# Feed-forward of the second layer: rows quantised three batches ahead, rounding constant on ScalarE, last batch in halves on VectorE

## Chip, core and metric

The kernel runs on one NeuronCore of a Trainium2 chip. The metric is the time of one execution on the device in microseconds. Its engines are named TensorE (PE, with its weight loads as PEld), VectorE (DVE), ScalarE (ACT), GpSimd (POOL) and SyncE (SP); each takes its instructions in the order of the program, and they meet at semaphores.

## What is computed

Two transformer layers on x of 8 batches x 256 rows x 128 columns. Only the feed-forward of the second layer bears on the change; everything ahead of it (attention, experts and the second layer's windowed attention) stays as it is.

```python
def fp4_quant_dequant(x):                 # blocks of 16 along the last dim
    scale = jnp.maximum(jnp.max(jnp.abs(xb), axis=-1, keepdims=True) / 6.0, 1e-12)
    idx = jnp.searchsorted(_MID, jnp.abs(xb / scale))
    q = _GRID[idx] * jnp.sign(xb / scale) * scale
...
h = _layernorm(x, axis=-1) * (1 + cb) + sb
gate = fp4_linear(h, w_gate)              # 128 -> 352; both operands quantised
y = fp4_linear(h, w_up)
u = jax.nn.silu(gate) * y
x = x + gb * fp4_linear(u, w_down)        # 352 -> 128
```

## The kernel before, in words

The second layer (`second_layer`) keeps all of x in SBUF, as two tiles of 128 rows per batch. Its program on each engine is a loop over batches b = -1 to 7 with eight slots k each (`slot(b, k, par)`), a software pipeline of the attention: VectorE's softmax shift (L1121 maximum, L1123 subtraction), ScalarE's exponential (L1284), TensorE's transposes (L1391), ScalarE's copy of them (L1236), TensorE's values (L1407), then combination of heads, output projection, gating (`gate_y`, L1137) and GpSimd's addition to x (`add_attention`, L1022). Behind the slots stands the feed-forward, a loop over the eight batches on each engine.

For a batch the feed-forward does this. VectorE makes statistics of the rows (`statistics`, L163 and L168), GpSimd the reciprocal deviation (`ff_rstd`, L177 to L182), ScalarE normalises into `fxn` (`normalise`, L1249), GpSimd modulates into h (`modulate`, L1028, L1029; h lies in the tensor that the profile calls w). VectorE quantises h to four bits with the object `qx` of class `Quantiser`, 256 elements per partition, in eight steps: block maximum (L2136), scale (L2138), reciprocal (L2140), v = h / scale (L2142), exponent bits of v (L2146, an integer `and`), rounding constant from them (L2148), sum (L2150), difference `grid` (L2152). GpSimd multiplies the grid by the scale (`rescale_x`, L2157, into `hq`). TensorE transposes (`turn_x`, L1439), ScalarE copies (`move_x`, L1265), TensorE multiplies by gate and up weights (`gate_up`, L1450), ScalarE takes Silu (`silu`, L1270), VectorE forms u (`product`, L1157) and quantises it with `qu` in the same eight steps on 704 elements. GpSimd rescales (`rescale_u`, L2157), TensorE transposes and projects (`down`, L1461, L1470) with ScalarE's copies between (`move_u`, L1274, L1275), VectorE gates (`gate_ffn`, L1162, into the one buffer `fyg`), GpSimd adds to x (`add_ffn`, L1042), and SyncE stores the batch.

The order in VectorE's loop is written by hand: in the iteration of batch b the eight steps of x of batch b + 2 alternate with the eight of u of batch b, so that no step directly follows the one whose result it reads. There is one scale buffer in each quantiser, so the next maximum waits until GpSimd has rescaled (`wait(chain.eng, self.done, i)`). The x quantisation of batch 0 stands in the slots of attention batch 7, four steps at k = 0 and four at k = 4, and that of batch 1 directly behind the slots. Each bank of PSUM and each of u, `uq`, `hq`, `fyg` exists once and is guarded by a semaphore.

## Time and profile before

| | |
|---|---|
| median of three runs (lowest, highest) | 554.58 us (552.97, 556.09) |
| the profiled execution, its span | 551.9 us, 550.1 us |
| PE busy, PEld busy | 410.6 us (75%), 304.1 us (55%) |
| DVE busy | 380.5 us (69%) |
| POOL, ACT busy | 300.9 us (55%), 260.5 us (47%) |
| mean granted TensorE clock | 0.884 of full speed |

The span runs from the first instruction to the last; the device time holds 1.8 us more. Shares are averages over stages with different limits, so the last 86 us have to be read for themselves. Lines L... are those of this kernel. In a row of the timeline a bracket gives how long the engine had stood idle before it, and for whom.

### The profile page before, as it was taken

The page shows a single profiled execution, that of the slowest core. Times are in us where ns is not written, and L with a number is a line of the kernel's source. Part 1 is how long each engine was busy: PE and PEld are TensorE (multiplying, and loading weights), DVE is VectorE, ACT ScalarE, POOL GpSimd, SP SyncE. Part 2 cuts the span into 40 slices and gives each one's busy share as a digit, 9 for nine tenths or more (in the row PEclk, how much of TensorE's full clock was granted, in tenths as well). Part 3 has the DMA queues.
Part 4 walks back from the last instruction along what each step waited for, and adds up shares of the span by engine and source line. Part 5 has one row for each costly group of instructions (what it writes and reads, how often), then busy time and mean ns, then how long its engine had stood idle before and what let it go on. Part 6 is the DMA issues. An engine that isn't in the chain of part 4 may idle for free. (4 is left out here: it accounts for less than half of the span.)

```text
span 550.1 us, 13850 instructions
## 1 busy us (share of the span) xinstructions
PE 410.6 (75%) x5066; PEld 304.1 (55%) x5066; DVE 380.5 (69%) x921; ACT 260.5 (47%) x547; POOL 300.9 (55%) x557
## 2 busy tenths in 40 slices
PE   4756989999877512899999528888888877675763
PEld 4334556666545511799999404555565554453542
DVE  3246476777876688368776326588888789899972
ACT  1134566656554213566655304666676677332210
POOL 2685477666523622776763366466777224547332
PEclk9978999999997555799999756999999999898985
DMA  7695000000000420133343100000000000000000
GB/s 203 232 330 225 3 1 4 1 0 1 3 2 2 154 76 12 58 87 77 84 73 59 39 10 14 17 21 22 16 10 18 3 1 1 2 10 11 20 19 20
DMA packets 22156, 26.71 MB, mean 49 GB/s; under 512 B 3296, under 2 KB 17520, under 8 KB 21712
## 3 DMA queue, kind: packets, MB, share of 16 engines
q1 hardware_dynamic: 18512, 20.54, 11.5%
q0 software_dynamic: 2496, 5.12, 4.5%
q8 instruction: 37, 0.61, 0.5%
q10 hardware_dynamic: 1088, 0.26, 0.2%
q14 instruction: 23, 0.19, 0.1%
HBM read 17.73 MB, written 8.18 MB: 47 GB/s over the span
## 5 line engine op out<-in xcount | busy, mean ns | idle before, releaser
L1723 POOL DMA_INDIRECT e_rows_in<-modulated_rows,e_token_i x46 | 49.5, 1077 | 36.6 <-DVE e_token_i L1842 20.4
L1121 DVE TENSOR_REDUCE b_nmax<-b_gu 128x4 f32<-128x512 f32 x64 | 43.4, 679 | 19.4 <-PE b_gu L1382 19.4
L1284 ACT ACTIVATE b_prob<-b_prob 128x512 f32<-128x512 f32 x64 | 40.5, 633 | 31.7 <-DVE b_prob L1123 31.6
L1960 ACT ACTIVATE e_hid<-e_H,b1T 128x256 f32<-128x256 f32 x92 | 36.1, 477 | 29.5 <-PE e_H L2054 29.5
L1236 ACT COPY b_pT<-b_T 128x512 f32<-128x512 f32 x64 | 37.3, 583 | 25.5 <-PE b_T L1391 25.4
L1391 PE MATMUL b_T<-con,b_prob 128*128 128x128 f32 x256 | 41.5, 286 | 10.5 <-ACT b_pT L1236 10.5
L1391 PEld LDWEIGHTS b_T<-con,b_prob 128*128 128x128 f32 x256 | 29.7, 145 | 32.3 <-issue 16.4
L509 POOL COPY a_V<-a_vtok 32x128 f32<-32x128 f32 (+1 forms) x128 | 36.9, 288 | 18.5 <-ACT a_gz L712 13.4
L1123 DVE TENSOR_TENSOR b_prob<-b_gu,b_nmax 128x512 f32<-128x512 f32 x64 | 44.3, 692 | 2.2
L741 ACT ACTIVATE a_prob<-a_prob 128x512 f32<-128x512 f32 x48 | 30.3, 631 | 27.0 <-DVE a_prob L593 26.6
L1602 POOL DMA_INDIRECT pair_rows<-expert_rows,place x32 | 33.9, 1058 | 14.0 <-issue 7.3
L591 DVE TENSOR_REDUCE a_nmax<-a_S 128x8 f32<-128x512 f32 x48 | 32.6, 679 | 10.7 <-PE a_S L849 10.7
L593 DVE TENSOR_TENSOR a_prob<-a_S,a_nmax 128x512 f32<-128x512 f32 x48 | 33.2, 691 | 6.7 <-PE a_T L869 3.2
L731 ACT COPY a_pT<-a_T 128x512 f32<-128x512 f32 x48 | 28.1, 585 | 19.8 <-PE a_T L869 19.4
L869 PE MATMUL a_T<-con,a_prob 128*128 128x128 f32 x192 | 30.8, 284 | 3.3 <-ACT a_pT L731 2.3
L1450 PE MATMUL b_gu<-b_wguT,b_hqT 128*128 128x352 f32 x64 | 27.6, 587 | 2.9 <-ACT b_hqT L1265 1.9
L1373 PE MATMUL b_gu<-maskb,identb 128*128 128x512 bf16 x64 | 24.8, 410 | 6.5 <-DVE b_prob L1123 6.3
L2065 PE MATMUL e_Y<-e_w,e_hid 128*128 128x128 f32 x240 | 29.1, 275 | 0.0
L869 PEld LDWEIGHTS a_T<-con,a_prob 128*128 128x128 f32 x192 | 21.5, 143 | 13.2 <-issue 7.1
L2065 PEld LDWEIGHTS e_Y<-e_w,e_hid 128*128 128x128 f32 x240 | 27.9, 192 | 0.0
L1382 PE MATMUL b_gu<-b_Kz,b_KQ 32*64 32x512 f32 x256 | 19.5, 667 | 10.6 <-POOL b_Kz L1015 10.6
L1015 POOL TENSOR_SCALAR b_Kz<-b_KQ,con 128x256 f32<-128x256 f32 x32 | 15.1, 489 | 19.7 <-ACT b_KQ L1223 19.6
(358 smaller groups left out, 1128.9 us busy)
## 6 DMA issues: line engine op xcount, KB each, us to landing
expert_rows<-e_y SPq DMA_DIRECT2D x23, 128.0 KB, 1.8
rows<-modulation SPq DMA_DIRECT2D x1, 2048.0 KB, 9.9
w<-in_L_ffn_W SPq DMA_DIRECT2D x1, 2048.0 KB, 15.5
expert_rows<-w SPq DMA_DIRECT2D x1, 2048.0 KB, 7.0
gates<-modulation SPq DMA_DIRECT2D x2, 512.0 KB, 4.8
e_rows<-modulation SPq DMA_DIRECT2D x1, 1024.0 KB, 4.7
out<-x SPq DMA_DIRECT2D x8, 128.0 KB, 1.8
x<-in_L_attn_x SPq DMA_DIRECT2D x1, 896.0 KB, 9.0
```

The lines of the kernel that those rows point to most:

```text
L509: last = nc.gpsimd.tensor_copy(V[par][row:row + W, windows[0]::J, :, 9 * r:9 * r + 8], src[:, 0:len(windows), :, r, :])
L593: nc.vector.tensor_tensor(prob[:, r, :].rearrange("p (h k) -> p h k", h=8), s3, mx.unsqueeze(2).to_broadcast([P, 8, 64]), ALU.subtract).th ...
L869: last = nc.tensor.transpose(bankT[:, P * i:P * i + P], prob[:, r, P * i:P * i + P], ident)
L1121: link(nc.vector.tensor_reduce(mx, s3, AX, ALU.max))
L1123: nc.vector.tensor_tensor(prob[:, p, :].rearrange("p (h k) -> p h k", h=4), s3, mx.unsqueeze(2).to_broadcast([P, 4, KW]), ALU.subtract).th ...
L1236: nc.scalar.copy(pT[:, u, :], bankT[:]).then_inc(s_pT, 1)
L1284: nc.scalar.activation(prob[:, k % 4, :], prob[:, k % 4, :], ACT.Exp).then_inc(s_prob, 1)
L1391: last = nc.tensor.transpose(bankT[:, P * i:P * i + P], prob[:, r, P * i:P * i + P], ident)
L1602: nc.gpsimd.indirect_dma_start(m["pair_rows"][:, k, t, :], None, m["row_dram"], bass.IndirectOffsetOnAxis(m["place"][:, k, t:t + 1], 0), b ...
L1723: nc.gpsimd.indirect_dma_start(rows_in[j % NX][:, t, :], None, m["h_dram"], bass.IndirectOffsetOnAxis(token_i[:, 2 * j + t:2 * j + t + 1], 0),
L1960: nc.scalar.activation(hid[j % 2][:, c, :], bankH[2 * (j % 2) + c // 2][:, SLOTS * (c % 2):SLOTS * (c % 2) + SLOTS], ACT.Gelu_apprx_tanh, ...
L2065: last = nc.tensor.matmul(bankY[j % 2][:, C * t:C * t + C], hid[j % 2][:, c, P * t:P * t + P], m["w2"][:, HC * j + c, :] if j < E else w2s ...
```

## The change

The feed-forward's quantisers become objects of a new class, `FourBit`, with five scale steps and two snap steps on VectorE and one step, `spacing`, on ScalarE between them: a Relu with scale 1.5 * 2^22 and bias -1.5 * 2^22, which is added back in the snaps' scalar_tensor_tensor. Each has two scale buffers. Rows are quantised three batches ahead (`AHEAD_X = 3`): batches 0 and 1 in the slots of attention batches 6 and 7, batch 2 behind them, batch b + 3 in iteration b. Gating and addition to x come one iteration later (`gate_ffn(b - 2)`, `add_ffn(b - 2)`). GpSimd normalises and modulates, mostly in the slots; `fxn` is gone and `hq` has two buffers. On TensorE the transposes of u (`turn_u`) are parted from the projection (`down`) and put ahead of `gate_up`. The last batch is rescaled, transposed, projected, gated and added in two halves of 128 rows, on VectorE instead of GpSimd.

```diff
+class FourBit:
...
+    def scale(self, k, i, eng, src3):
...
+        if k == 0:
+            wait(eng, self.done, i - 1)
+            wait(eng, self.chain, at)
+            self.mark(v.tensor_reduce(sc, src3, AX, ALU.max, apply_absolute_value=True))
...
+        else:
+            wait(eng, self.rounded, i)
+            self.mark(v.tensor_scalar(self.mag[:].bitcast(I32), self.v[:].bitcast(I32), EXPONENT, None, ALU.bitwise_and))
+
+    def spacing(self, act, i, low):
+
+        act.wait_ge(self.chain, self.MARKS * i + 5)
+        self.nc.scalar.activation(self.mag[:], self.mag[:], ACT.Relu, bias=low, scale=ROUND).then_inc(self.relu, 1)
+
+    def snap(self, k, i, eng):
+        v = self.nc.vector
+        if k == 0:
+            eng.wait_ge(self.relu, self.first(i))
+            self.mark(v.scalar_tensor_tensor(self.sum[:], self.mag[:], ROUND, self.v[:], ALU.add, ALU.add))
+        else:
+            wait(eng, self.done, i)
+            eng.wait_ge(self.chain, self.MARKS * i + 6)
+            v.scalar_tensor_tensor(self.grid[:], self.sum[:], ROUND, self.mag[:], ALU.subtract, ALU.subtract).then_inc(self.rounded, 1)
...
+    MODULATE = {(B - 3, 7): 0, (B - 2, 1): 1, (B - 2, 4): 2, (B - 2, 6): 3, (B - 1, 1): 4}
...
             def modulate(b):
 
-                pool.wait_ge(s_fxn, b + 1)
+                pool.wait_ge(m["s_ff_rstd"], b + 1)
                 hb = h[:, T * b:T * b + T, :]
-                link(nc.gpsimd.tensor_tensor(hb, fxn[:], rows[:, 2, b, :].unsqueeze(1).to_broadcast([P, T, C]), ALU.mult))
+                for t in range(T):
+                    at = T * b + t
+                    last = nc.gpsimd.tensor_scalar(h[:, at, :], x[:, at, :], m["ff_rstd"][:, at:at + 1], m["ff_shift"][:, at:at + 1],
+                                                   ALU.mult, ALU.add)
+                link(last)
+                link(nc.gpsimd.tensor_tensor(hb, hb, rows[:, 2, b, :].unsqueeze(1).to_broadcast([P, T, C]), ALU.mult))
...
-            rescale_x(1)
+            modulate(5)
+            rescale_x(2)
             for b in range(B):
-                if b == 0:
-                    modulate(3)
                 if b == 1:
                     add_attention(B - 1)
-                if has(b, 0, B - 2):
-                    rescale_x(b + 2)
-                rescale_u(b)
+                if b + AHEAD_X < B:
+                    rescale_x(b + AHEAD_X)
+                if b < LASTB:
+                    rescale_u(b)
                 if b == 0:
                     add_attention(B - 2)
...
+                if b in (1, 2):
+                    ff_rstd(nc, pool, m, B - 3 + b)
+                    modulate(B - 3 + b)
+                if b > 1:
+                    add_ffn(b - 2)
+            add_ffn(B - 2)
...
+            def finish_half(t):
+                dve.wait_ge(s_y, B + t)
+                if t == 0:
+                    dve.wait_ge(s_x, B)
+                bank = (bankY[:, 0:C], bankX[1][:, 0:C])[t]
+                link(nc.vector.tensor_tensor(fyg[:, t, :], bank, rows[:, 3, LASTB, :], ALU.mult))
...
             def slot(b, k, par):
-                if b == LASTB and k in (0, 4):
-                    for i in range(k, k + 4):
-                        step_x(i, 0)
+                if b >= B - 2 and k == 0:
+                    for i in range(5):
+                        scale_x(i, b - (B - 2))
+                if b >= B - 2 and k == 4:
+                    for i in range(2):
+                        qx.snap(i, b - (B - 2), dve)
...
-            move_u(B - 1)
+            for t in range(T):
+                move_half(t)
...
             for b in range(B):
+                if b > 0:
+                    turn_u(b - 1)
                 if b + 1 < B:
                     gate_up(b + 1)
                 if b > 0:
                     down(b - 1)
-                if b + 2 < B:
-                    turn_x(b + 2)
                 if b == 0:
                     job(B - 1, "CT")
                     pe.wait_ge(read["Y"], B - 1)
                     job(B - 1, "Y")
-            down(B - 1)
+                if b + 2 < B:
+                    turn_x(b + 2)
```

On VectorE, the end of the iteration of batch 4 stands thus before, from the exponent steps on (qx is the quantiser of rows, qu that of u; w in the last row is u):

```order
L2146 TENSOR_SCALAR qx_mag<-qx_v 128x256
L2146 TENSOR_SCALAR qu_mag<-qu_v 128x704
L2148 TENSOR_SCALAR qx_mag<-qx_mag 128x256
L2148 TENSOR_SCALAR qu_mag<-qu_mag 128x704
L2150 TENSOR_TENSOR qx_sum<-qx_v,qx_mag 128x256
L2150 TENSOR_TENSOR qu_sum<-qu_v,qu_mag 128x704
L2152 TENSOR_TENSOR qx_grid<-qx_sum,qx_mag 128x256
L2152 TENSOR_TENSOR qu_grid<-qu_sum,qu_mag 128x704
L1162 TENSOR_TENSOR b_fyg<-b_J,rows 128x256
L1157 TENSOR_TENSOR w<-b_gu,b_sg 128x704
```

And now, in the same iteration:

```order
L959 TENSOR_SCALAR qx_mag<-qx_v 128x256
L959 TENSOR_SCALAR qu_mag<-qu_v 128x704
L1243 TENSOR_TENSOR b_fyg<-b_J,rows 128x256
L970 SCALAR_TENSOR_TENSOR qx_sum<-qx_mag,qx_v 128x256
L974 SCALAR_TENSOR_TENSOR qx_grid<-qx_sum,qx_mag 128x256
L970 SCALAR_TENSOR_TENSOR qu_sum<-qu_mag,qu_v 128x704
L974 SCALAR_TENSOR_TENSOR qu_grid<-qu_sum,qu_mag 128x704
L1215 TENSOR_TENSOR w<-b_gu,b_sg 128x704
```

The two constants are gone, the gating (now of batch 2) stands ahead of the sums, and the sum and the difference of one quantiser follow each other.

On TensorE an iteration of the loop over batches reads thus before (b_gu is the gate and up product, b_O and b_J with w the transposes of u, b_J with b_wdT the down projection, b_T the transposes of hq):

```order
L1450 MATMUL b_gu<-b_wguT,b_hqT 128x352 x4
L1461 MATMUL b_O<-con,w 128x128 x4
L1461 MATMUL b_J<-con,w 96x128 x2
L1470 MATMUL b_J<-b_wdT,b_uT 128x128 x6
L1439 MATMUL b_T<-con,b_hq 128x128 x2
```

And now:

```order
L1551 MATMUL b_O<-con,w 128x128 x4
L1551 MATMUL b_J<-con,w 96x128 x2
L1540 MATMUL b_gu<-b_wguT,b_hqT 128x352 x4
L1580 MATMUL b_J<-b_wdT,b_uT 128x128 x6
L1529 MATMUL b_T<-con,w 128x128 x2
```

The transposes of u stand ahead of the gate and up product of the next batch.

On GpSimd, the iteration of batch 2 (with the row statistics and the modulation of batch 7) reads now as follows; before, the addition L1042 stood directly behind ff_shift, and two modulating operations behind it:

```order
L978 TENSOR_TENSOR w<-qx_grid,qx_sc 128x256
L978 TENSOR_TENSOR w<-qu_grid,qu_sc 128x704
L177 TENSOR_SCALAR ff_veps<-ff_mv 128x2
L178 TENSOR_SCALAR ff_veps<-ff_mv 128x2
L180 TENSOR_TENSOR ff_rstd<-ff_veps,mhalf 128x2
L182 TENSOR_TENSOR ff_shift<-ff_rstd,ff_veps 128x2
L1090 TENSOR_SCALAR w<-x,ff_rstd,ff_shift 128x128 x2
L1093 TENSOR_TENSOR w<-w,rows 128x256
L1094 TENSOR_TENSOR w<-w,rows 128x256
L1107 TENSOR_TENSOR x<-x,b_fyg 128x256
```

The addition to x is now the last of ten.

## Rows read from the trace of the kernel before

**Rows 1.** Windows: busy microseconds of each engine, clock, DMA, feed-forward of layer 2.

```profile
464.00:550.00 86.00, 55.05 (x308) 38.54 (x307) 68.37 (x148) 22.36 (x48) 38.58 (x45) 0.83 0.05 13
```

**Rows 2.** Timeline of VectorE (start, us, instruction), products L1157 that begin periods.

```profile
466.60 0.89 DVE L1157 TENSOR_TENSOR w<-b_gu,b_sg 128x704 f32<-128x704 f32 x1
...
487.53 0.88 DVE L1157 TENSOR_TENSOR w<-b_gu,b_sg 128x704 f32<-128x704 f32 x1
...
506.94 0.87 DVE L1157 TENSOR_TENSOR w<-b_gu,b_sg 128x704 f32<-128x704 f32 x1
...
515.87 0.88 DVE L1157 TENSOR_TENSOR w<-b_gu,b_sg 128x704 f32<-128x704 f32 x1
...
523.69 0.88 DVE L1157 TENSOR_TENSOR w<-b_gu,b_sg 128x704 f32<-128x704 f32 x1
...
532.77 0.88 DVE L1157 TENSOR_TENSOR w<-b_gu,b_sg 128x704 f32<-128x704 f32 x1
```

**Rows 3.** Timeline of VectorE inside period P5.

```profile
517.24 0.89 DVE L2136 TENSOR_REDUCE qu_sc<-w 128x44 f32<-128x704 f32 x1 [0.17 <-POOL w L2157]
...
519.01 0.88 DVE L2142 SCALAR_TENSOR_TENSOR qu_v<-w,qu_rs 128x704 f32<-128x704 f32 x1
519.80 0.28 DVE L2146 TENSOR_SCALAR qx_mag<-qx_v 128x256 int32<-128x256 int32 x1
...
520.44 0.28 DVE L2148 TENSOR_SCALAR qx_mag<-qx_mag 128x256 f32<-128x256 f32 x1
...
521.08 0.41 DVE L2150 TENSOR_TENSOR qx_sum<-qx_v,qx_mag 128x256 f32<-128x256 f32 x1
521.41 0.88 DVE L2150 TENSOR_TENSOR qu_sum<-qu_v,qu_mag 128x704 f32<-128x704 f32 x1
```

**Rows 4.** Timelines: GpSimd's modulation, then VectorE's bitwise step beside it.

```profile
501.29 1.37 POOL L1028 TENSOR_TENSOR w<-b_fxn,rows 128x256 f32<-128x256 f32 x1
...
502.00 0.81 DVE L2146 TENSOR_SCALAR qx_mag<-qx_v 128x256 int32<-128x256 int32 x1
```

**Rows 5.** Timelines around P1: GpSimd's addition, VectorE's gating and statistics.

```profile
477.92 0.72 POOL L1022 TENSOR_TENSOR x<-x,b_yg 128x256 f32<-128x256 f32 x1
...
479.16 0.42 DVE L1137 TENSOR_TENSOR b_yg<-b_J,rows 128x256 f32<-128x256 f32 x1 [1.91 <-PE b_J L1367]
...
482.72 0.48 DVE L163 BATCH_NORM_STATS2 ff_stats<-x 128x6 f32<-128x128 f32 x2
```

**Rows 6.** Timeline of GpSimd in P3.

```profile
497.41 1.38 POOL L2157 TENSOR_TENSOR w<-qu_grid,qu_sc 128x704 f32<-128x704 f32 x1
...
500.42 0.91 POOL L1042 TENSOR_TENSOR x<-x,b_fyg 128x256 f32<-128x256 f32 x1
```

**Rows 7.** Timeline of TensorE, two gate and up products; then a window.

```profile
516.90 2.60 PE L1450 MATMUL b_gu<-b_wguT,b_hqT 128*128 128x352 f32 x8 [0.61 <-DVE w L1157]
...
524.87 4.32 PE L1450 MATMUL b_gu<-b_wguT,b_hqT 128*128 128x352 f32 x8 [0.46 <-ACT b_hqT L1265]
...
524.00:527.00 3.00, 2.54 (x6) 1.55 (x7) 2.10 (x5) 0.37 (x1) 1.94 (x2) 0.65 0.04 11
```

**Rows 8.** Timeline of VectorE at the start of attention batch 7.

```profile
447.17 0.42 DVE L2136 TENSOR_REDUCE qx_sc<-w 128x16 f32<-128x256 f32 x1 [1.27 <-POOL w L1029]
...
448.46 0.68 DVE L1121 TENSOR_REDUCE b_nmax<-b_gu 128x4 f32<-128x512 f32 x1
```

**Rows 9.** Groups by shape, ScalarE from 464 us (busy, mean ns, idle before).

```profile
L1270 ACT ACTIVATE b_sg<-b_gu 128x704 f32<-128x704 f32 x8 | 6.1, 758 | 23.3 <-PE b_gu L1450 23.3
```

**Rows 10.** Timeline of VectorE in P6, two waits.

```profile
525.36 0.89 DVE L2136 TENSOR_REDUCE qu_sc<-w 128x44 f32<-128x704 f32 x1 [0.79 <-POOL w L2157]
...
532.43 0.42 DVE L1162 TENSOR_TENSOR b_fyg<-b_J,rows 128x256 f32<-128x256 f32 x1 [1.53 <-PE b_J L1470]
```

**Rows 11.** Timelines of TensorE and VectorE in the tail.

```profile
543.29 2.93 PE L1470 MATMUL b_J<-b_wdT,b_uT 128*128 128x128 f32 x12 [0.94 <-ACT b_uT L1275]
...
546.26 0.42 DVE L1162 TENSOR_TENSOR b_fyg<-b_J,rows 128x256 f32<-128x256 f32 x1 [6.70 <-PE b_J L1470]
```

More of the change, by code:

```diff
@@ L922, in _, with __init__, sb, mark @@
             run(pe, NU, slot, lambda: None)
+class FourBit:
+    MARKS = 6
+    def __init__(self, nc, ctx, name, n, relu, first):
+        def sb(s, shape):
+            return ctx.enter_context(nc.sbuf_tensor(f"{name}_{s}", shape, F32))
+        self.nc, self.n, self.relu, self.first = nc, n, relu, first
+        self.sc, self.rs = sb("sc", [P, 2, n // 16]), sb("rs", [P, n // 16])
+        self.v, self.mag, self.sum, self.grid = (sb(s, [P, n]) for s in ("v", "mag", "sum", "grid"))
+        self.rounded, self.done, self.chain = (ctx.enter_context(nc.semaphore(f"{name}_{s}")) for s in ("rounded", "quantised", "chain"))
+    def mark(self, ins):
+        ins.then_inc(self.chain, 1)
+    def scale(self, k, i, eng, src3):
+        v, sc, at = self.nc.vector, self.sc[:, i % 2], self.MARKS * i
+        if k > 0:
+            eng.wait_ge(self.chain, at + k)
+        if k == 0:
+            wait(eng, self.done, i - 1)
+            wait(eng, self.chain, at)
+            self.mark(v.tensor_reduce(sc, src3, AX, ALU.max, apply_absolute_value=True))
+        elif k == 1:
+            self.mark(v.tensor_scalar(sc, sc, 1.0 / 6.0, 1e-12, ALU.mult, ALU.max))
+        elif k == 2:
+            self.mark(v.reciprocal(self.rs[:], sc))
+        elif k == 3:
+            self.mark(v.scalar_tensor_tensor(self.v[:].rearrange("p (g k) -> p g k", k=16), src3, TIE,
+                                             self.rs[:].unsqueeze(2).to_broadcast([P, self.n // 16, 16]), ALU.mult, ALU.mult))
+        else:
[13 more added lines that the diff above has]
+            v.scalar_tensor_tensor(self.grid[:], self.sum[:], ROUND, self.mag[:], ALU.subtract, ALU.subtract).then_inc(self.rounded, 1)
+    def rescale(self, eng, v, i, out):
+        eng.wait_ge(self.rounded, i + 1)
+        v.tensor_tensor(out.rearrange("p (g k) -> p g k", k=16), self.grid[:].rearrange("p (g k) -> p g k", k=16),
+                        self.sc[:, i % 2].unsqueeze(2).to_broadcast([P, self.n // 16, 16]), ALU.mult).then_inc(self.done, 1)
@@ L1192, in _ @@
                     slot(b, k, b % 2)
-            for k in range(8):
-                step_x(k, 1)
+            for k in range(5):
+                scale_x(k, 2)
+            for k in range(2):
+                qx.snap(k, 2, dve)
             for b in range(B):
+                ahead = b + AHEAD_X < B
                 product(b)
@@ L1241, in read_o @@
                 nc.scalar.copy(OL[:], bankO[:]).then_inc(s_OL, 1)
-            def normalise(b):
-                act.wait_ge(m["s_ff_rstd"], b + 1)
-                wait(act, s_h, b)
-                for t in range(T):
-                    at = T * b + t
-                    last = nc.scalar.activation(fxn[:, t, :], x[:, at, :], ACT.Identity, bias=m["ff_shift"][:, at:at + 1],
-                                                scale=m["ff_rstd"][:, at:at + 1])
-                last.then_inc(s_fxn, 1)
             def move_weights(i):
@@ L1289, in slot @@
                         evacuate(b + db, (par + db) % 2, name)
-                if b == LASTB - 1 and k == 6:
-                    normalise(0)
+                if b >= B - 2 and k == 2:
+                    qx.spacing(act, b - (B - 2), low[:])
                 if b == LASTB:
@@ L1320, in _ @@
                     evacuate(B - 1, 1, "CT")
-                if b > 0:
-                    move_u(b - 1)
                 if b + 2 < B:
                     move_x(b + 2)
-                if b == 3:
-                    normalise(7)
-            move_u(B - 1)
+            for t in range(T):
+                move_half(t)
         @block.tensor
@@ L1451, in gate_up, with turn_u @@
                 last.then_inc(s_gu, 1)
-            def down(b):
+            def turn_u(b):
                 pe.wait_ge(qu.done, b + 1)
@@ L1462, in down, with turn_half, down_half @@
                 last.then_inc(s_uT, 1)
+            def turn_half(t):
+                pe.wait_ge(s_half, t + 1)
+                if t == 0:
+                    pe.wait_ge(s_uTe, LASTB)
+                for c, (at, w) in enumerate(FCH):
+                    last = nc.tensor.transpose(bankU[t][0:w, P * c:P * c + P], uq[:, FH * t + at:FH * t + at + w], ident)
+                last.then_inc(s_uT, 1)
+            def down_half(t):
+                pe.wait_ge(s_uTe, B + t)
+                if t == 0:
+                    pe.wait_ge(s_yg, LASTB)
+                bank = (bankY[:, 0:C], bankX[1][:, 0:C])[t]
+                for c, (at, w) in enumerate(FCH):
+                    last = nc.tensor.matmul(bank, uT[0:w, c, t, :], wdT[0:w, c, :], start=c == 0, stop=c == 2)
+                last.then_inc(s_y, 1)
+            def down(b):
                 pe.wait_ge(s_uTe, b + 1)
@@ L1525, in _ @@
                     job(B - 1, "Y")
-            down(B - 1)
+                if b + 2 < B:
+                    turn_x(b + 2)
+            for t in range(T):
+                turn_half(t)
+            for t in range(T):
+                down_half(t)
 def build(nc, io, out):
```

113 lines of the change are left out of this document (65 added, 48 removed).

## The prediction

> **What bounds the kernel now.** I read the windows first, then VectorE's timeline, then the waits of the other engines in the same stretch. From 464 us on only the feed-forward of layer 2 is left: 86 of the 550 us, and VectorE is busy for 68.4 of them, TensorE for 55.1, GpSimd for 38.6 [rows 1]. So VectorE's list of instructions sets the pace, and the few gaps in it are what else there is to win. The eight products u = gate x up (L1157) mark the periods: P0 and P1 take 20.93 us together, P2 and P3 19.41, P4 8.93, P5 7.82, P6 9.08, and 17.32 us pass from the last product to the end of the span [rows 2]. P5 is the cleanest: no statistics, no modulation beside it, one wait of 0.17 us (0.24 with its issue). The others are longer for reasons that can be named. In P1 VectorE stands 1.91 us before the gating L1137, put down to TensorE, and GpSimd's attention addition ends at 478.64, only half a microsecond before it [rows 5]. In P6 it waits 0.79 us for GpSimd's rescaling, since the next scale would overwrite the one being read, and 1.53 us for the down projection [rows 10]. In P0 to P4 GpSimd works beside it: its 128x256 operation took 1.37 us, and VectorE's bitwise step over 256 elements took 0.81 us where P5 shows 0.28 [rows 3, 4]. One instruction of the one engine stands until one of the other is over, about 0.53 us a meeting.
>
> **The change, part by part.**
>
> *Rounding constant to ScalarE.* One instruction leaves VectorE per quantisation. In P5 the pair (x and u) takes 520.44 to 521.08, 0.64 us [rows 3]; a u alone costs 0.56 (0.53 and a gap). The two tensor_tensor become scalar_tensor_tensor over two SBUF operands. The profile has that form in qu_v: 0.88 us for 704 elements, like qu_sum's 0.88 [rows 3]; I price them alike. The new order runs x sum, x grid, u sum, u grid, so each grid step follows its own sum directly; interleaved it did not. I put 0.12 us on each such pair, bounded by 0 and 0.2. The way over ScalarE: its 704-element Silu takes 0.758 us [rows 9]; with a bias from memory I take 0.85, bounds 0.76 and 1.0. With x and u both at work it is hidden: between the end of the u exponent step and u sum lie fyg (0.34), x sum and x grid (0.8). In a period with u alone only fyg covers it, and VectorE waits until 0.95 after the exponent step; that replaces 0.56 + 0.34. So a clean x-and-u period is 3.93 - 0.24 up to the exponent steps, 0.64 for them, 0.34 fyg, 2.28 for sums and grids (521.08 to 523.36) and 0.24 of exposed pairs: 7.2 us against 7.82. A clean u-only period is 6.76 before (9.08 less 0.79 and 1.53) and 6.8 after. The arithmetic moved away gains there nothing.
>
> The Trainium skill speaks against this part: "Vector Engine (DVE) Microarchitecture Reference", section 7, says that scalar_tensor_tensor with two sources in SBUF that are not bf16 halves throughput. By that rule two steps of 704 and two of 256 would add about 2.0 us per batch, some 15 us in all. The row of qu_v does not agree with it: 0.88 us, the time of the tensor_tensor.
>
> *Two scale buffers, later gating.* The scale no longer waits for the rescaling, and gating moves a period later, behind the exponent steps. Both waits of P6 go.
>
> *Rows three ahead.* The last x quantisation is in P4, so P5 is now u-only. In exchange batch 0's rows are quantised inside attention batch 6. Before, batch 7 began with a wait of 1.27 us and 1.29 us of scaling on the path (447.17 to 448.46) [rows 8], and four steps stood before its second half with a modulation beside them. Now batches 6 and 7 each open with five steps, 1.7 us, of which I take 0.9 as hidden (TensorE's scores are not ready when VectorE arrives), and the snaps fall where VectorE waits anyway. That is plus 0.8 in batch 6, minus 1.3 in batch 7's first half with one GpSimd meeting, minus 1 in its second, and plus 1 to 1.5 behind it, where the third quantisation meets the modulation and the new ScalarE step stands ahead of Silu. I take 0 for all until P0 starts, from -1 to +1.5.
>
> *Rescaling against sums.* GpSimd's rescaling of x used to start beside the last grid step; now x grid is followed by u sum and u grid, both over two SBUF operands. By [rows 4] one meeting costs VectorE 0.5 us: a new cost in each of P0 to P4, bounds 0 and 0.6. For the gated sums on GpSimd beside the small scaling steps I add 0.3 in P4 to P7.
>
> *GpSimd's order.* The normalisation of rows goes from ScalarE to GpSimd (two 128x128 tensor_scalar; I price each at half the 0.72 of the addition of 256 elements [rows 5]). Modulations within the feed-forward fall from five to two, and what GpSimd does before the ffn addition grows. Three waits must be followed. (1) gate_y(7) in P1 needs the attention addition of batch 6, which comes behind rescale_u(0): rescaling 1.38 [rows 6] and addition 0.72 [rows 5] end 2.25 us into P1, while the product ends at 0.87. A stall of 1.4 stays of the 1.91. (2) In P3 the gating of batch 1 overwrites fyg, and needs add_ffn(0), queued behind rescale_u(2), ff_rstd(7) and the whole modulation 7. Rescaling started at 497.41 and the statistics' chain behind it ended at 500.42, so 3.2 us into P3; then 0.7 for the two normalisations and three operations of the addition's size, at 0.75 to 0.8 with the gaps, make 6.3 (bounds 5.5 and 7.6), whereas VectorE arrives at 4.6. A new wait of 1.7. (3) In P2 no such wait: fyg is free.
>
> *TensorE's order.* turn_u now goes ahead of gate_up, so the next product hangs on the previous u: rescaling done at 1.5 to 1.8 into the period, transposes 0.9 (an estimate: under half of the tail's 2.5 for transposes and copies, below), gate_up, Silu 0.8. gate_up took 2.60 us at the upper clock level and 4.32 us at 524.87, where the granted clock was 0.65 after an idle stretch [rows 7]. The product is free at 6.1 or at 7.8. The periods P0 to P3 are longer than both; P4 to P6 are not longer than the second. I add 0.2 to 0.5 there for half of them being at the lower level (1.2 GHz).
>
> *The tail.* Before: grid ends 6.4 after the product, at 539.2, rescaling 1.39, transposes and copies 2.5, down 2.93, gating at 546.26, addition, and 2.6 of store [rows 11]. After: grid ends 7.1 (with the ScalarE wait and 0.3); two halves on VectorE 0.5 each, the second hidden; the first half's transposes and copies 1.4, so 9.1; both downs 2.93 give 12.1 at the lower clock; gating and addition of the last half 0.7, store 2.6: 15.4 against 17.32.
>
> **The sum.** Start 0. P0: 7.2 with a gating in fyg's place, 0.4 for a wait for TensorE, 0.75 for the combination of heads, 0.5 for one meeting, and 0.15: 9.0. P1: 2.3 until gate_y starts, 3.2 from there to the exponent steps (it includes the gating's 0.33), 0.75 for statistics (0.48 and the aggregation behind them [rows 5]), 0.64, 2.52 and one meeting of 0.5: 9.9; both together 18.9 from 20.93. P2: 7.2 + 0.75 + 1.5 for three meetings = 9.4. P3: 6.3 + 0.4 + 2.5 + 0.5 = 9.7; together 19.1 from 19.41. P4: 7.2 + 0.5 + 0.3 = 8.0 from 8.93. P5: 6.8 + 0.5 = 7.3 from 7.82. P6: 7.2 from 9.08. Tail 15.4 from 17.32. The gains are 2.0, 0.3, 0.95, 0.5, 1.9 and 1.9: 7.6 us. The profiled execution took 551.9 (span 550.1); the median of the runs is 554.58, 2.7 more, from 552.97 to 556.09. 554.6 less 7.6 is **547.0 us**.
>
> **The rivals.** (a) Larger gain: GpSimd slips between the sums without holding VectorE (2.5 us less over five periods), the P3 wait falls short by its own missing collisions (1.5), and TensorE stays at the upper level (1). For it: beside the PSUM-reading product the rescaling never stretched. Against: [rows 4]. It gives 554.6 - 12.5 = 542. Chance 0.2. (b) The loop u grid, rescaling, transposes, gate_up, Silu takes over, since TensorE idles 1.5 us or more in each period and meets every gate_up at the lower level: P4 to P6 take 8 to 8.7, together 2.5 more: 549.5. For it: 4.32 us after an idle stretch. Against: a late gate_up closes the next gap. Chance 0.12. (c) No change: the added quantisation in batch 6 is not repaid in batch 7 (1.5), and stalls (1) and (2) with their meetings eat another 5: 553.5. Chance 0.08. (d) Slower: the scalar_tensor_tensor over two full tensors runs at half rate, where qu_v's second operand is a broadcast one. Per batch 1.5 (u) and 0.5 (x) come on, 14 us with the tail, less the 7.6: 561. From 0.5 us more per sum or grid step it decides. Against: qu_v reads 704 full elements and has the pace of the others. Chance 0.05. The forecast keeps 0.55.
>
> **From these to the numbers.** The range 541 to 551.5 takes in the forecast with its bounds, (a) and (b), and leaves about 2 in 10 outside. A change of 0.5%, 2.8 us, is what a measurement of this kernel can tell from none. Faster by more: (a), (b) and nearly all of the forecast, 0.86; within: (c) and a rest, 0.09; slower 0.05.
>
> **What would show it.** In the changed profile: qu_sum and qu_grid at 0.88 (step one; 1.6 would be (d)); a wait before VectorE's u sum in P5 to P7 of some 0.5 us for ScalarE; a wait before fyg in P3 of 1 to 2 us for GpSimd's addition; one before gate_y(7) of about 1.4; u sum or u grid, or the gap before it, longer by 0.5 in P0 to P4; P6 without a wait for the down projection; last gating about 12 us after the last product. Wrong would make it: attention batches 6 and 7 longer by more than 1.5 us together, or products that wait for Silu in more than three periods.

## The result and the profile after

| | before | after |
|---|---|---|
| median of 13 runs each (lowest, highest) | 553.44 us (550.72, 556.09) | 547.32 us (544.24, 551.71) |
| ratio after / before, 95% interval | | 0.988 [0.986, 0.990] |
| span of the profiled execution, its time | 550.1, 551.9 | 546.0, 547.9 |
| from the first product (P0) to the end of the span | 83.5 | 76.0 |

The kernel became 1.2% faster; 547.0 us was forecast. The medians differ by 6.1 us, where the forecast had a gain of 7.6, and the two profiled spans by only 4.1. The code ahead of the change is the same in both, but the profiled execution of after came 2.34 us later to the head combination of attention batch 5 (431.17 against 428.83 us, `b_rec`). From there to the end it took 114.8 us against 121.3: 6.4 less, which agrees with the medians. One of the four runs of e8 below (550.76 us) fell in a slower state and is left out of its median and ratio.

The window over the feed-forward of after, with the columns of [rows 1] (busy time and count of PE, PEld, DVE, ACT, POOL, then clock, DMA, GB/s):

```profile
464.00:546.00 82.00, 53.74 (x313) 39.83 (x311) 66.17 (x135) 29.80 (x57) 35.00 (x46) 0.84 0.05 14
```

VectorE is still the busiest, with little idle time behind the first product. Its groups from P0 on say which steps it was (busy us, mean ns of one, idle ahead and releaser):

```profile
L974 DVE SCALAR_TENSOR_TENSOR qu_grid<-qu_sum,qu_mag 128x704 f32<-128x704 f32 x8 | 8.4, 1045 | 0.8
L970 DVE SCALAR_TENSOR_TENSOR qu_sum<-qu_mag,qu_v 128x704 f32<-128x704 f32 x8 | 7.1, 893 | 1.9 <-ACT qu_mag L964 1.9
L955 DVE SCALAR_TENSOR_TENSOR qu_v<-w,qu_rs 128x704 f32<-128x704 f32 x8 | 7.1, 884 | 0.1
L1243 DVE TENSOR_TENSOR b_fyg<-b_J,rows 128x256 f32<-128x256 f32 x7 | 2.9, 418 | 3.1 <-POOL x L1107 3.1
...
L1233 DVE TENSOR_TENSOR b_fyg<-b_J,rows 128x128 f32<-128x128 f32 x1 | 0.3, 291 | 2.5 <-PE b_J L1569 2.5
```

The waits with a releaser there (1.9 for ScalarE in all, 3.1 for GpSimd, 2.5 in the tail) and 1.45 before the attention gating L1195, put down to GpSimd's addition, are the larger ones that are left. The mean of u grid is 1045 ns where u sum has 893: some grid steps are stretched, and the timeline of P0 and P5 shows which.

```profile
477.84 1.19 DVE L974 SCALAR_TENSOR_TENSOR qu_grid<-qu_sum,qu_mag 128x704 f32<-128x704 f32 x1
...
520.41 0.53 DVE L959 TENSOR_SCALAR qu_mag<-qu_v 128x704 int32<-128x704 int32 x1
520.86 0.42 DVE L1243 TENSOR_TENSOR b_fyg<-b_J,rows 128x256 f32<-128x256 f32 x1
521.89 0.89 DVE L970 SCALAR_TENSOR_TENSOR qu_sum<-qu_mag,qu_v 128x704 f32<-128x704 f32 x1 [0.61 <-ACT qu_mag L964]
522.88 0.89 DVE L974 SCALAR_TENSOR_TENSOR qu_grid<-qu_sum,qu_mag 128x704 f32<-128x704 f32 x1
```

In P5 rows are no longer quantised, and GpSimd runs nothing beside u's sum and grid: they take 0.89 each, and ScalarE's step shows as a wait of 0.61. In P0 u grid took 1.19 beside GpSimd's rescaling of rows (477.14 to 478.28), while u sum, which that rescaling met as well, kept 0.89.

The longest wait is in P3. VectorE's timeline, then GpSimd's:

```profile
498.08 0.88 DVE L1215 TENSOR_TENSOR w<-b_gu,b_sg 128x704 f32<-128x704 f32 x1
...
501.00 0.88 DVE L955 SCALAR_TENSOR_TENSOR qu_v<-w,qu_rs 128x704 f32<-128x704 f32 x1
...
501.99 0.52 DVE L959 TENSOR_SCALAR qu_mag<-qu_v 128x704 int32<-128x704 int32 x1
505.66 0.42 DVE L1243 TENSOR_TENSOR b_fyg<-b_J,rows 128x256 f32<-128x256 f32 x1 [3.14 <-POOL x L1107]
```

```profile
498.30 1.39 POOL L978 TENSOR_TENSOR w<-qu_grid,qu_sc 128x704 f32<-128x704 f32 x1 [0.89 <-DVE qu_grid L974]
499.77 0.24 POOL L177 TENSOR_SCALAR ff_veps<-ff_mv 128x2 f32<-128x2 f32 x1
500.08 0.22 POOL L178 TENSOR_SCALAR ff_veps<-ff_mv 128x2 f32<-128x2 f32 x1
500.38 0.71 POOL L180 TENSOR_TENSOR ff_rstd<-ff_veps,mhalf 128x2 f32<-128x2 f32 x1
501.17 0.76 POOL L182 TENSOR_TENSOR ff_shift<-ff_rstd,ff_veps 128x2 f32<-128x2 f32 x1
502.04 1.23 POOL L1090 TENSOR_SCALAR w<-x,ff_rstd,ff_shift 128x128 f32<-128x128 f32 x2
503.35 0.72 POOL L1093 TENSOR_TENSOR w<-w,rows 128x256 f32<-128x256 f32 x1
504.15 0.72 POOL L1094 TENSOR_TENSOR w<-w,rows 128x256 f32<-128x256 f32 x1
504.83 0.72 POOL L1107 TENSOR_TENSOR x<-x,b_fyg 128x256 f32<-128x256 f32 x1
```

The addition is the last of a queue that goes on without a wait from 498.30, and ends at 505.55. VectorE is there at 502.5.

Last, the tail, timelines of TensorE and VectorE; it answers to [rows 11]:

```profile
540.11 1.65 PE L1569 MATMUL b_J<-b_wdT,b_uT 128*128 128x128 f32 x6
...
541.56 1.49 PE L1569 MATMUL b_T<-b_wdT,b_uT 128*128 128x128 f32 x6
...
541.80 0.29 DVE L1233 TENSOR_TENSOR b_fyg<-b_J,rows 128x128 f32<-128x128 f32 x1 [2.50 <-PE b_J L1569]
542.20 0.29 DVE L1236 TENSOR_TENSOR x<-x,b_fyg 128x128 f32<-128x128 f32 x1
543.08 0.29 DVE L1233 TENSOR_TENSOR b_fyg<-b_T,rows 128x128 f32<-128x128 f32 x1 [0.59 <-PE b_T L1569]
```

The last gating begins 12.35 us after the last product (530.73), where it was 13.49 before, and only 0.29 + 0.29 us of work follow it.

The periods between products, with those of before and the forecast:

| | P0 | P1 | P2 | P3 | P4 | P5 | P6 | tail | from P0 |
|---|---|---|---|---|---|---|---|---|---|
| before | 9.78 | 11.15 | 9.70 | 9.71 | 8.93 | 7.82 | 9.08 | 17.33 | 83.5 |
| forecast | 9.0 | 9.9 | 9.4 | 9.7 | 8.0 | 7.3 | 7.2 | 15.4 | 75.9 |
| after | 8.99 | 10.03 | 9.10 | 10.81 | 7.76 | 7.04 | 7.04 | 15.27 | 76.0 |

Of the 7.5 us, P6 and the tail gave about 2.05 each, P0 and P1 together 1.9, P4 1.2 and P5 0.8. P2 and P3 together became 0.5 us longer, where 0.3 shorter was forecast.

### The profile page after: what moved, and what is told of

Read it like the earlier page. It is cut to its first block and busy times, and to the rows that moved or that the text cites. A ratio compares the mean times of both kernels' runs of the same rounds, so it can differ in the third digit from the quotient of the medians.

```text
span 546.0 us, 13864 instructions
## 1 busy us (share of the span) xinstructions
PE 409.1 (75%) x5066; PEld 305.1 (56%) x5066; DVE 379.4 (69%) x910; ACT 265.0 (49%) x549; POOL 304.1 (56%) x572
## 5 line engine op out<-in xcount | busy, mean ns | idle before, releaser
L1540 PE MATMUL b_gu<-b_wguT,b_hqT 128*128 128x352 f32 x64 | 24.9, 541 | 1.1 <-DVE b_prob L1181 1.1
```

## The experiments

My theory was the forecast's own list: independent prices that add up. Its rivals: the tail's clock or the loop through Silu hides what an edit saves, and waits that are removed come back elsewhere. All runs are variants of the kernel after. Since the executions differ by some us ahead of the change, I compare the stretch from P0, and within it P0 to P4 together (46.69 us in after), which the clock in the tail does not touch. These stretches come from one profiled execution for each kernel. Where an edit does not touch P0 to P4 they took 46.70 us (e7) and 46.95 (e4, where a product waited 0.22 for Silu in P4), so differences of about 0.3 us there say nothing. The ratios rest on 4 runs for each variant (3 in e8), 10 for e4 and e5, 6 for e9 and e10, against runs of before beside them (medians 554.78 for e1 to e4, 554.11 for e5 to e8, 553.83 for e9 and e10). The intervals of e1, e2, e3, e6, e7 and e8 overlap or touch that of after, 0.986 to 0.990, so what these edits do is read from the stretches and not shown by the times.

| run | median us | ratio to before, 95% | P0 to P4 | tail | from P0 |
|---|---|---|---|---|---|
| e1, addition first | 544.34 | 0.983 [0.978, 0.988] | 44.59 | 14.96 | 74.0 |
| e2, attention addition first | 546.61 | 0.987 [0.981, 0.992] | 45.94 | 13.52 | 73.7 |
| e3, constant on VectorE | 547.87 | 0.990 [0.984, 0.995] | 48.91 | 15.06 | 78.0 |
| e4, whole last batch | 550.89 | 0.994 [0.991, 0.998] | 46.95 | 17.67 | 78.8 |
| e5, gate_up first | 551.85 | 0.998 [0.994, 1.002] | 50.55 | 14.85 | 82.7 |
| e6, u rescaled first | 547.91 | 0.988 [0.983, 0.993] | 46.47 | 13.54 | 74.4 |
| e7, modulation later | 546.04 | 0.987 [0.981, 0.992] | 46.70 | 15.24 | 76.0 |
| e8, snaps interleaved | 543.61 | 0.980 [0.973, 0.986] | 45.69 | 13.97 | 74.1 |
| e9, e1 + e2 + e6 + e7 | 542.29 | 0.978 [0.975, 0.981] | 43.76 | 14.84 | 72.6 |
| e10, e1 + e2 + e7 + e8 | 541.28 | 0.976 [0.974, 0.978] | 43.23 | 13.82 | 70.8 |

**e1.** GpSimd adds the feed-forward's result before it modulates.

```diff
+                if b > 1:
+                    add_ffn(b - 2)
                 if b in (1, 2):
                     ff_rstd(nc, pool, m, B - 3 + b)
                     modulate(B - 3 + b)
-                if b > 1:
-                    add_ffn(b - 2)
```

> GpSimd adds the ffn result of batch b - 2 directly behind the rescaling of u, ahead of the statistics and the modulation of batches 6 and 7; nothing else changes. Theory: VectorE's wait of 3.14 us before the gating in P3 (changed kernel) is the queue in front of this addition, so it goes and P3 falls from 10.81 to 8 to 8.8 us (its work is 7.6, meetings with the modulation come back, up to 1). Rival: TensorE and Silu are the next limit in P3 (Silu was over at 505.46, 7.4 us after the product that began P3 at 498.08), then P3 cannot fall below 7.5 and other periods move by less than 0.3. Second rival: the wait only moves to P4, which then grows from 7.76 by as much as P3 loses. Whole: 2 to 2.8 us below the changed kernel, about 545.

P3 fell from 10.81 to 8.45, and the wait is gone, in P4 too (GpSimd, then VectorE):

```profile
494.69 1.38 POOL L978 TENSOR_TENSOR w<-qu_grid,qu_sc 128x704 f32<-128x704 f32 x1 [0.89 <-DVE qu_grid L974]
496.04 0.72 POOL L1107 TENSOR_TENSOR x<-x,b_fyg 128x256 f32<-128x256 f32 x1
...
501.00 1.26 POOL L1094 TENSOR_TENSOR w<-w,rows 128x256 f32<-128x256 f32 x1
```

```profile
499.00 0.42 DVE L1243 TENSOR_TENSOR b_fyg<-b_J,rows 128x256 f32<-128x256 f32 x1
```

Of the 3.14 us, 2.36 came back as time in P3. The other 0.8 went into meetings: with VectorE no longer standing still beside the modulation, u sum took 1.41 and u grid 1.23 us in this period, and GpSimd's last modulating step 1.26 instead of 0.72. So the wait was on the path, and what it hid was worth a quarter of it. P4 grew by 0.29, so P0 to P4 are 2.10 shorter.

**e2.** The attention addition of batch 6 stands ahead of the rescalings of iteration 0.

```diff
-                if b == 1:
-                    add_attention(B - 1)
+                if b in (0, 1):
+                    add_attention(B - 2 + b)
                 if b + AHEAD_X < B:
                     rescale_x(b + AHEAD_X)
                 if b < LASTB:
                     rescale_u(b)
-                if b == 0:
-                    add_attention(B - 2)
```

> GpSimd adds the attention result of batch 6 ahead of the two rescalings of iteration 0, not behind them. Theory: the wait of 1.45 us before the gating of batch 7 in P1 is for this addition alone, so it goes and P1 falls from 10.03 to about 8.6. Rival: behind it the output projection of TensorE ends late (before, the wait was put down to TensorE), then some of it stays, with TensorE as the one waited for; in the changed kernel that product began at 477.87 and took 0.68, so it was over 1.1 us before the product on VectorE began, and I expect none. Second rival: P2 must then wait for Silu, since gate_up of 4.79 us at the lower clock ended at 486.67, 7.7 us after the product: P1 cannot fall below about 8.5. Whole: about 1.3 us below the changed kernel.

The wait of 1.45 before gate_y is gone and P1 fell by 1.49, but P0 grew by 0.50: the addition now stands beside the exponent step of u, which took 1.07 us instead of 0.52 (GpSimd, then VectorE).

```profile
475.15 0.73 POOL L1082 TENSOR_TENSOR x<-x,b_yg 128x256 f32<-128x256 f32 x1 [4.54 <-DVE b_yg L1193]
```

```profile
475.18 1.07 DVE L959 TENSOR_SCALAR qu_mag<-qu_v 128x704 int32<-128x704 int32 x1
```

P4 grew by 0.26 for a product that waited for Silu, which makes 0.75 less in P0 to P4. e4, which leaves P4 as it is, has about the same growth there, so the edit itself is worth nearer to 1.0. The rest of the 2.4 from P0 is the tail, where TensorE ran mostly at its upper level. The windows over its last steps, e2 first, then after:

```profile
535.90:541.50 5.60, 3.89 (x24) 3.15 (x23) 3.29 (x8) 0.97 (x4) 0.72 (x1) 0.82 0.18 50
```

```profile
537.90:543.60 5.70, 4.95 (x21) 3.94 (x19) 2.30 (x8) 1.07 (x4) 0.72 (x1) 0.50 0.10 26
```

I take this for no effect of the edit: e9 holds it too and its tail took 14.84, while e6 and e8 do not and took 13.54 and 13.97. What decides the level there no run shows.

**e3.** The rounding constant is formed on VectorE again, in the order of after, as are tensor_tensor sums and differences.

```diff
-    def spacing(self, act, i, low):
+    def spacing(self, i, eng):
...
-        self.nc.scalar.activation(self.mag[:], self.mag[:], ACT.Relu, bias=low, scale=ROUND).then_inc(self.relu, 1)
+        self.mark(self.nc.vector.tensor_scalar(self.mag[:], self.mag[:], 1.0, ROUND, ALU.max, ALU.mult))
...
```

> The rounding constant goes back to VectorE (tensor_scalar with maximum and product, directly behind the exponent steps), sum and difference are tensor_tensor again, ScalarE's step is gone; all the rest of the change stays. Theory: sum and difference cost the same in both forms (0.88 to 0.89 for 704 elements). In P0 to P4 the constant costs VectorE 0.64 us less what the gaps in front of sums (0.1 a period) take: 0.4 to 0.6 longer each. In P5 to P7 the wait for ScalarE (0.6) goes and 0.56 comes: within 0.1. P3 has its 3.1 us wait and hides it: unchanged. Sum 1.6 to 2.4 us above the changed kernel, about 549. Rival: the scalar_tensor_tensor is dearer than it looks beside GpSimd, then periods P0 to P4 get no longer.

P0 to P6 took 62.9 us instead of 60.8: moving the constant away gained 2.1 us there in the profiled executions. By the device times it is less sure: the ratios 0.990 and 0.988 have overlapping intervals. It came from the periods with rows. P3, which I expected unchanged behind its wait, is part of it with 0.44. P5 and P6 together took 13.98 against 14.08, with one wait of 0.42 for Silu in them, so a u-only period gains nothing, as forecast.

**e4.** The last batch goes the old way: GpSimd rescales, one `turn_u`, `down`, gating and addition of 256 rows. The extract shows VectorE's part.

```diff
-            for t in range(T):
-                rescale_half(t)
             gate_ffn(B - 2)
-            for t in range(T):
-                finish_half(t)
+            gate_ffn(B - 1)
...
```

> The last batch is rescaled by GpSimd, transposed, projected, gated and added whole, as before the change; all the rest stays. Theory: the halves gain what prediction gave them, so from the last product to the end of the span it takes 17.3 to 17.9 us (before: 17.32, with 0.6 more for ScalarE's step and its gap less 0.56 for the constant) against 15.27: 2.0 to 2.6 us above the changed kernel. Rival: the gain of the tail came from the earlier gating of batch 6, not from the halves, then the tail takes under 16 us.

Tail 17.67 against 15.27, both with the down projections at TensorE's lower level (granted clock 0.50 from 540.0 to 547.2 here): the halves together with their work on VectorE are worth 2.4 us, a third of the whole gain. The run does not part the two. Its last gating:

```profile
547.18 0.42 DVE L1243 TENSOR_TENSOR b_fyg<-b_J,rows 128x256 f32<-128x256 f32 x1 [4.30 <-PE b_J L1576]
```

**e5.** TensorE multiplies gate and up of the next batch ahead of the transposes of u, as before the change.

```diff
-                if b > 0:
-                    turn_u(b - 1)
                 if b + 1 < B:
                     gate_up(b + 1)
                 if b > 0:
+                    turn_u(b - 1)
                     down(b - 1)
```

> On TensorE the transposes of u go back behind gate_up, all the rest of the change stays. Theory: ScalarE copies the transposed u ahead of its rounding step in the program, so the step for the next u waits for TensorE: gate_up starts after the product (0.9), takes 2.5 to 4.8, transposes 0.8 to 1.6, copies 0.85, so the step starts 5 to 8 us into a period instead of at 3.9 to 4.5. VectorE then waits for ScalarE before its sums, 0.5 to 3 us in each of P1, P2, P4 to P7: the whole is 6 to 14 us above the changed kernel. Rival: VectorE's own list covers it, since silu comes earlier; then it stays within 1 us and the reordering was not needed.

6.6 us longer from P0, nearly the whole gain. The waits stand before the sums, for ScalarE: 1.55 us in P2, 2.66 in P4, 1.37 in P6, and the largest of them in P5:

```profile
529.05 0.89 DVE L970 SCALAR_TENSOR_TENSOR qu_sum<-qu_mag,qu_v 128x704 f32<-128x704 f32 x1 [3.07 <-ACT qu_mag L964]
```

ScalarE's timeline in the same place, and TensorE's first entry there:

```profile
527.39 0.59 ACT L1359 COPY b_uT<-b_O 128x512 f32<-128x512 f32 x1 [7.07 <-PE b_J L1551]
527.87 0.37 ACT L1360 COPY b_uT<-b_J 96x256 f32<-96x256 f32 x1
528.13 0.89 ACT L964 ACTIVATE qu_mag<-qu_mag,b_low 128x704 f32<-128x704 f32 x1
```

```profile
522.40 4.30 PE L1540 MATMUL b_gu<-b_wguT,b_hqT 128*128 128x352 f32 x8 [2.49 <-DVE w L1215]
```

ScalarE takes 0.89 us for the step. It is late because the copies of transposed u stand ahead of it in its queue, and those waited 7.07 us for transposes that TensorE did only behind gate_up (ended 526.70), where in after they stand ahead of it. With the sums hanging on ScalarE, the new order on TensorE is a condition of the change and not a detail of it. My prediction named the new order's risk and not that it carried the rest.

**e6.** GpSimd rescales u ahead of the rows of batch b + 3.

```diff
-                if b + AHEAD_X < B:
-                    rescale_x(b + AHEAD_X)
                 if b < LASTB:
                     rescale_u(b)
+                if b + AHEAD_X < B:
+                    rescale_x(b + AHEAD_X)
```

> GpSimd rescales u before the rows of three batches ahead. Theory: the rows' rescaling, which met u sum and u grid (u grid 1.12 or 1.19 us instead of 0.89, GpSimd 1.14 instead of 0.62), now runs beside the product, that reads PSUM, so u grid takes 0.89 and P0 to P4 lose 0.2 to 0.3 each, 1.2 in all; but everything behind it on GpSimd comes 0.6 later, which lengthens the waits of P1 and P3 by 0.6 each if their queues include it. Then the whole stays within 0.5 of the changed kernel. Rival: the longer u grid is not this meeting, then it stays at 1.12.

```profile
L974 DVE SCALAR_TENSOR_TENSOR qu_grid<-qu_sum,qu_mag 128x704 f32<-128x704 f32 x8 | 7.1, 892 | 0.8
```

The meeting is gone from u grid (892 ns against 1045, 1.2 us in all), but P0 to P4 shortened by 0.22 only, which is within what two executions of the same code differ by. The wait before gate_y grew from 1.45 to 2.03, as expected; that before the gating in P3 stayed at 3.14, where 0.6 more was expected. So about half of the gain went into a longer wait, and the other half I have not traced.

**e7.** The modulation of batch 4 stands in slot 4 of attention batch 7 instead of slot 1, away from the scale steps of rows of batch 1.

```diff
-    MODULATE = {(B - 3, 7): 0, (B - 2, 1): 1, (B - 2, 4): 2, (B - 2, 6): 3, (B - 1, 1): 4}
+    MODULATE = {(B - 3, 7): 0, (B - 2, 1): 1, (B - 2, 4): 2, (B - 2, 6): 3, (B - 1, 4): 4}
```

> The modulation of batch 4 moves from slot 1 to slot 4 of attention batch 7 on GpSimd. Theory: beside it the fourth and fifth scale step took 0.94 and 0.70 us instead of 0.42 and 0.43, on the path ahead of the softmax of batch 7: that start comes 0.8 us earlier and the stretch from the last head combination of batch 5 to P0 falls from 38.8 to 38.0. Rival: those steps hide in the wait for TensorE's scores, then the stretch does not change. Second rival: the modulation meets the two snap steps in slot 4 instead, but there VectorE waited 0.57 for TensorE, so at most 0.3 of the gain is lost.

The same two scale steps, first in after and then in e7:

```profile
449.94 0.94 DVE L955 SCALAR_TENSOR_TENSOR qx_v<-w,qx_rs 128x256 f32<-128x256 f32 x1
450.91 0.70 DVE L959 TENSOR_SCALAR qx_mag<-qx_v 128x256 int32<-128x256 int32 x1
```

```profile
448.89 0.42 DVE L955 SCALAR_TENSOR_TENSOR qx_v<-w,qx_rs 128x256 f32<-128x256 f32 x1
449.35 0.29 DVE L959 TENSOR_SCALAR qx_mag<-qx_v 128x256 int32<-128x256 int32 x1
```

The two steps shrink by 0.93, and the interval of attention batch 7 from 16.91 to 15.94 us. Batch 6, which the edit does not touch, took 18.70 instead of 17.08 in this execution, with a dip of the clock in it, so by itself the run could not settle the sum; e9 and e10, which hold the same edit and had no dip, do (below).

**e8.** The snap steps of rows and u alternate: x sum, u sum, x grid, u grid.

```diff
-                if ahead:
-                    for k in range(2):
-                        qx.snap(k, b + AHEAD_X, dve)
-                for k in range(2):
-                    qu.snap(k, b, dve)
+                for k in range(2):
+                    if ahead:
+                        qx.snap(k, b + AHEAD_X, dve)
+                    qu.snap(k, b, dve)
```

> VectorE's order of the snaps becomes x sum, u sum, x grid, u grid instead of x sum, x grid, u sum, u grid. Theory: no step directly follows its own sum, which saves 0.1 to 0.2 us each; but u sum now comes 0.5 us earlier and must wait for ScalarE's step over 704 elements (it ended 1.9 us after the u exponent step began when the x step stood before it): in P2 to P4 about 0.3 of waiting, in P0 and P1 about 0.7. Rows' rescaling meets only u grid. Sum over P0 to P4 within 1 us of the changed kernel's 46.7. Rival: the meeting with GpSimd costs more than 0.3 and goes, then the sum falls by over 1.5 us.

P0 to P4 are 1.0 us shorter, at the edge of what was expected. u grid is back at 886 ns (one u sum was stretched instead, the mean of the sums is 942), and the gaps behind each sum are closed, for which u sum waits 0.3 to 0.4 us for ScalarE in three of the periods (P0, P1, P4). The wait before gate_y grew from 1.45 to 1.81. P5 took 7.71 because one product waited 0.91 for Silu.

**e9 and e10.** The single edits together.

> All four moves at once: GpSimd rescales u before the rows, adds the feed-forward's result before it modulates, adds attention batch 6 first, and the modulation of batch 4 stands later in the slots of attention batch 7. If each measured wait is a cost of its own, the stretch from P0 on takes 76.0 less 1.5 (wait in P1), less 2.4 (wait in P3, as in the run with the addition first) and less 0 to 0.8 (rescaling beside u grid): 71.4 to 72.2 us, and the median some 541 to 543 us, about 5 us under the changed kernel. Rival: the waits are partly one and the same slack; with them gone the loop rescaling, transposes, gate and up product, Silu sets the pace (about 7.5 to 8 us a period when the product runs at the lower clock level), new waits of VectorE for ScalarE's Silu appear in P0 to P4, and the stretch takes 73.5 us or more, the median 544 or more.

> The three moves without the order of the rescalings (addition before modulation, attention addition first, later modulation), with the snap steps of rows and u interleaved as in the run before, which let rescaling and u grid miss each other. By the separate costs: 76.0 less 1.5, less 2.4, less 0.9 to 1.5 (sum P0 to P4 with interleaving measured 45.7 against 46.7), plus 0 to 0.5 for waits of u sum for ScalarE: 70.6 to 72.1 us from P0 on, median 540 to 543. Rival as in the run beside it: the loop through Silu sets the pace, and because interleaving ends u grid no later but lets u sum wait for ScalarE 0.3 to 0.4 us a period, it gives no more than the other, 73.5 us or more.

Per window, from the head combination of attention batch 5 to that of 6, to that of 7, and from P0 on; e9 first, then e10:

```profile
429.70:446.78 17.08, 13.84 (x224) 9.61 (x224) 14.95 (x31) 11.66 (x22) 12.63 (x24) 1.00 0.00 1
446.78:462.75 15.97, 12.64 (x218) 8.47 (x218) 14.71 (x31) 11.50 (x24) 5.28 (x11) 1.00 0.01 2
467.55:540.10 72.55, 48.56 (x298) 36.61 (x298) 61.51 (x125) 25.49 (x50) 29.89 (x38) 0.88 0.05 15
```

```profile
434.05:451.12 17.07, 13.85 (x224) 9.61 (x224) 14.94 (x32) 11.67 (x22) 12.63 (x24) 1.00 0.00 1
451.12:467.08 15.96, 12.65 (x218) 8.47 (x218) 14.70 (x31) 11.52 (x24) 5.27 (x11) 1.00 0.01 2
471.88:542.70 70.82, 47.58 (x298) 35.81 (x298) 61.37 (x125) 25.64 (x50) 31.25 (x38) 0.88 0.06 16
```

Batch 7 takes 15.97 and 15.96 us against 16.91 in after, as it did in e7 (15.94): the 0.95 repeats. In P0 to P4, e10 saved 3.46 us where its parts had saved 2.10 + 0.75 + 1.00 = 3.85 singly, e9 2.93 of 2.10 + 0.75 + 0.22 = 3.07. So the waits are nearly independent costs, as far as one profiled execution of each can tell. e10's 70.82 from P0 is inside what adding foretold (70.6 to 72.1), but its tail is 1.45 shorter than that of after by the clock; with after's tail it would be 72.3, just outside. e9's 72.55 lies between that sum (71.4 to 72.2) and its rival (73.5 or more). The rival's mechanism did not come: no product waited for Silu in either. What e9 lost is a wait that moved: its statistics-and-modulation chain now delays the next block maximum, in P4. GpSimd's timeline, then VectorE's:

```profile
500.19 2.37 POOL L1090 TENSOR_SCALAR w<-x,ff_rstd,ff_shift 128x128 f32<-128x128 f32 x2
```

```profile
504.19 0.42 DVE L949 TENSOR_REDUCE qx_sc<-w 128x16 f32<-128x256 f32 x1 [1.16 <-POOL w L1094]
```

The two normalisations took 2.37 us instead of 0.88; beside them VectorE's timeline has the sum and grid of u back to back (500.35 to 502.23). e10 has no such wait. Both beat the changed kernel clearly; between the two the intervals overlap.

## Why the prediction came right, step by step

Nearly all the mechanisms named in it came, several at another size, and the 0.3 us between forecast and median flatters the sum. The gain was 6.1 us, not 7.6. The forecast subtracted 7.6 from 554.58, the median of three runs, and 13 runs of before gave 553.44. The waits and meetings that it named as signs are there, and neither sign of being wrong came: attention batches 6 and 7 took 33.99 us together against 34.11, and no product of P0 to P6 waited for Silu.

**Rounding constant and price of the sums: right.** u sum and u grid take 0.89 us where GpSimd runs nothing beside them, so rival (d) is refuted by the trace; the argument from qu_v held. The Trainium skill, "Vector Engine (DVE) Microarchitecture Reference", section 7, says that this form with two SBUF sources that are not bf16 loses half its throughput; the trace does not agree, with 0.89 us for the sum and 0.88 for e3's tensor_tensor over the same shape. ScalarE's step took 0.88 us where 0.85 was taken, and its wait in P5 to P7 is 0.61 where about 0.5 was foretold. e3 gives the part's worth: 2.1 us in the profiled stretch.

**Scale buffers, later gating, rows three ahead: right as far as the trace shows.** P6 has neither of its two waits (0.79 and 1.53 before) and fell from 9.08 to 7.04, about a quarter of the gain. No run takes these parts back one by one, so their single worth is argued from the waits and not shown. The 0.3 put on GpSimd's addition beside the small scaling steps came: the scale step of u took 0.51 us in P5, and 0.19 in the last period of e4.

**Tail: right,** 15.27 against 15.4, with the last gating 12.35 after the product; e4 shows that the last batch's new way is its cause, and rules out the earlier gating of batch 6. The steps were at TensorE's lower level, as the sum had it. At the upper one tails took 13.5 to 14.0 (e2, e6, e8, e10): this term can move by 1.5 us with the clock.

**TensorE's order: allowance too high, weight missed.** Of the "0.2 to 0.5" put on it in P5 and P6 nothing came in after: within P0 to P6 no product waits for Silu, so rival (b), with 8 to 8.7 us in P4 to P6, is out. Its mechanism exists at a smaller size, though: in the same stretch single products waited 0.19 to 0.30 us in e1, e2, e4 and e6, and P6 took 7.42 to 7.44 there. And e5 shows that without the new order 6.6 of the 7.5 us would be lost.

**The wait in P1: right,** 1.45 against 1.4. Its worth was not: e2 took it away and gained 0.75 to 1.0 net in P0 to P4, since the addition then met the exponent step in P0.

**The wait in P3: its place and cause right, its size off by 1.4,** the largest error: 3.14 against 1.7. The step that failed is the one that made GpSimd's queue end 6.3 us into the period. It ended at 7.5 (505.55 less 498.08), just inside the bound of 7.6. The statistics ended 3.85 into it instead of 3.2, ff_shift taking 0.76 with qu_v beside it, where it takes 0.20 undisturbed (448.60 us); the normalisations took 1.23, where two at 0.36 were taken (undisturbed 0.88). VectorE came at 4.4, not 4.6. I had priced meetings on VectorE and not on GpSimd, where the critical chain ran.

**Rescaling against sums: mechanism right, size half.** u grid grew by 0.23 to 0.30 per meeting, not 0.5. e6 shows the mechanism, since u grid is back at 0.89 without them; that they were worth time it does not show, as P0 to P4 hardly moved.

**Start of P0: net 0 forecast, +1.02 measured.** From the head combination of batch 5 to P0 it is 38.79 us against 37.77. By parts (to batch 6, to batch 7, to P0): before 16.26, 17.85, 3.66; after 17.08, 16.91, 4.80. So batch 6 cost 0.82 (forecast 0.8), the third quantisation 1.14 (1 to 1.5). Batch 7 gave back 0.94 instead of 2.3: the failing step is "minus 1.3 with one GpSimd meeting". There were two, in qx_v and qx_mag, and moving the modulation away yields 1.9 (e7, e9, e10).

Period P2 was 0.3 shorter than forecast, P4 0.24, P5 0.26, P6 0.16, and the tail 0.13, which paid for P3; from P0 the sum is 76.0 against 75.9. That is compensation of errors, and so luck: +1.1 (P3) and +0.1 (P1) against five small ones. Luck too is that the start's +1.0, which the forecast had at 0, stands against a median of before 1.1 below the one it subtracted from.

## What to carry to other kernels

When an engine's queue decides a wait, add up the whole queue ahead of the awaited instruction with the durations it has beside the other engine, not its undisturbed ones, and put what others wait for at its head: four reorderings without any new operation (two of additions, the later modulation, the interleaved snaps) took the ratio to before from 0.988 to 0.976, as much again as the change. A step that is handed to another engine also inherits that engine's queue, and what its earlier entries wait for (e5). Compare stretches between fixed instructions, not spans, where the part ahead varies by more than the effect.
